# A fused conditioned projection and feed-forward block: merged matrices with the sign made in place on GpSimd, all engine orders rewritten, x and y laid out per batch

### What is the reference?

```python
output = einsum('bsi,oi->bso', x, W) + b
sign = 2 * mask - 1
h = output + einsum('bsi,bio->bso', x, sign) * coeff[:, None, None]
up, gate = h @ W_up.T, silu(h @ W_gate.T)        # 512 -> 1376
return x + (gate * up) @ W_down.T                # 1376 -> 512
```

### What was edited?

Batches 4 to 7 keep their merged matrices. GpSimd now turns the mask into the sign within the mask's own buffer (`sign_in_place`), and VectorE forms coeff * sign + W from that and from w directly; W - coeff and its buffer are gone. The order of all calls on all five instruction streams is written out anew: masks are loaded in the order 0, 2, 1, 4, 3, and so on; batch 4 is projected before the first gate product, 5 and 6 back to back; the first product of chunk c + 1 stands ahead of the last two of chunk c for many chunks; the first of the down products is cut into ten pieces (`down_first`), two of which stand inside the stage before. 14 instead of 8 warm-up matmuls are issued. The bias is loaded first. x is held and loaded as [partition, batch, k, token], one contiguous 2 KB piece for each partition and batch, and the output gets buffers of its own.

```diff
+M_TYPE = (4, 5, 6, 7)
...
-        xT = at("xT", [P, KT, B * S], o_x)
+        xT = at("xT", [P, B, KT, S], o_x)
...
-        w_minus_c = at("w_minus_c", [P, 2, 2, D], o_act + 9 * 4096)
+        y = [at(f"y{n}", [P, TH], o_ft + 26624 + 2048 * n if n < 7 else o_bias) for n in range(8)]
...
+            load_bias()
             load_x(0)
-            for k in range(KT):
-                load_w(k)
+            load_w(0)
+            load_w(2)
+            load_w(1)
+            load_coeff()
+            load_w(3)
             load_x(1)
+            load_gate(0)
             load_mask(0)
+            load_x(4)
+            load_gate(1)
             load_x(2)
-            load_mask(1)
-            sp.dma_start(bias[:, :], b_d.partition_broadcast(P)).then_inc(s_bias_in, 16)
-            sp.dma_start(coeff[:, :], coeff_d.partition_broadcast(P)).then_inc(s_coeff_in, 16)
             load_x(3)
             load_mask(2)
-            load_gate(0)
+            load_mask(1)
+            load_mask(4)
             load_mask(3)
...
-            def less_c(b):
-                for i in range(2):
-                    if b > BH:
-                        pool.wait_ge(s_m[i], b - BH)
-                    nc.gpsimd.tensor_scalar(w_minus_c[:, i, :, :], w[:, 2 * i:2 * i + 2, :], neg_c[:, b:b + 1], None,
-                                            ALU.add).then_inc(s_wc[i], 1)
...
+            def sign_in_place(b, i):
+                pool.wait_ge(s_mask_in[b % 2][i], 16 * (b // 2 + 1))
+                tiles = mask[:, b % 2, 2 * i:2 * i + 2, :]
+                nc.gpsimd.tensor_scalar(tiles.bitcast(f32), tiles, 2.0, -1.0, ALU.mult, ALU.add).then_inc(s_sg[b % 2][i], 1)
...
+            clear_warm()
+            clear_zeros()
+            make_ident()
+            split_w(2)
+            make_sign(0, 1)
+            make_sign(2, 1)
+            make_sign(1, 1)
+            sign_in_place(4, 0)
+            sign_in_place(4, 1)
+            make_sign(3, 1)
+            sign_in_place(5, 0)
+            sign_in_place(5, 1)
+            sign_in_place(6, 0)
+            sign_in_place(6, 1)
+            sign_in_place(7, 0)
+            sign_in_place(7, 1)
+            s1(0)
...
             def make_m(b, i):
-                v.wait_ge(s_mask_in[b % 2][i], 16 * (b // 2 + 1))
-                v.wait_ge(s_wc[i], b - BH + 1)
-                tiles = mask[:, b % 2, 2 * i:2 * i + 2, :]
-                nc.vector.scalar_tensor_tensor(out=tiles.bitcast(f32), in0=tiles, scalar=two_c[:, b:b + 1],
-                                               in1=w_minus_c[:, i, :, :], op0=ALU.mult, op1=ALU.add).then_inc(s_m[i], 1)
+                v.wait_ge(s_sg[b % 2][i], nth(b))
+                v.wait_ge(s_coeff_in, 16)
+                for k in (2 * i, 2 * i + 1):
+                    v.wait_ge(s_w_in[k], 16)
+                tiles = mask[:, b % 2, 2 * i:2 * i + 2, :].bitcast(f32)
+                nc.vector.scalar_tensor_tensor(out=tiles, in0=tiles, scalar=coeff[:, b:b + 1],
+                                               in1=w[:, 2 * i:2 * i + 2, :], op0=ALU.mult, op1=ALU.add).then_inc(s_m[b % 2][i], 1)
...
+            split_w(0)
+            split_x(0)
+            split_w(1)
+            make_sign(0, 0)
+            split_w(3)
+            split_x(1)
+            add_bias(0)
+            split_x(2)
+            make_sign(2, 0)
+            split_x(3)
+            split_x(4)
+            add_sign(0)
+            make_sign(1, 0)
+            add_bias(1)
+            add_bias(2)
+            make_m(4, 0)
+            add_sign(1)
+            make_sign(3, 0)
+            m_low(4, 0)
+            make_m(4, 1)
+            split_hT(0)
+            add_bias(3)
+            add_sign(2)
+            split_hT(1)
+            add_sign(3)
+            make_m(5, 0)
+            m_low(4, 1)
+            m_low(5, 0)
+            evacuate_h(4)
+            split_hT(2)
+            split_hT(3)
+            make_m(5, 1)
+            gate_lo(2)
+            split_x(5)
+            make_m(6, 0)
+            t_sums(4)
+            gate_lo(3)
+            m_low(6, 0)
+            make_m(6, 1)
+            m_low(5, 1)
+            gate_lo(4)
+            split_x(6)
+            evacuate_h(5)
+            m_low(6, 1)
+            gate_lo(5)
+            t_low(4)
+            evacuate_h(6)
+            make_m(7, 0)
+            make_m(7, 1)
+            t_sums(5)
+            gate_lo(6)
+            m_low(7, 0)
+            gate_lo(7)
+            t_low(5)
+            split_x(7)
+            m_low(7, 1)
+            t_sums(6)
+            evacuate_h(7)
+            gate_lo(8)
+            gate_lo(9)
+            t_low(6)
+            t_sums(7)
+            gate_lo(10)
+            weights_lo(0)
+            t_low(7)
+            up_a(0)
+            weights_lo(1)
+            up_b(0)
...
+            def down_first(i, p):
+                out = d_a[i][:, :]
+                pe.wait_ge(s_dfhi, 1)
+                pe.wait_ge(s_af0hi, p + 1)
+                pe.wait_ge(s_silu_a, C)
+                mm(out, df_hi[0][:, p, i, :], af_hi[0][:, p, :], start=(p == 0))
+                pe.wait_ge(s_af0lo, p + 1)
+                mm(out, df_hi[0][:, p, i, :], af_lo[0][:, p, :])
+                pe.wait_ge(s_dflo, 1)
+                last = mm(out, df_lo[0][:, p, i, :], af_hi[0][:, p, :])
+                if p == NP - 1:
+                    last.then_inc(s_q, 1)
+
+            def down(n, i):
+                s, out, first = n % 2, (None, d_a, d_b, d_e, d_b, d_c, d_b)[n][i], n == 3
...
+            warm_up(14)
+            project_w(0)
+            project_w(1)
+            project_sign(0)
+            project_w(2)
+            transpose_h(0)
+            project_sign(1)
+            project_sign(2)
+            project_w(3)
+            transpose_h(1)
+            project_sign(3)
+            transpose_h(2)
+            transpose_h(3)
+            project(4)
+            p1_early(0)
+            transpose_h(4)
+            p1_late(0)
+            p1_early(1)
+            p1_late(1)
+            p2(0)
+            p1(2)
+            p2(1)
+            p1(3)
+            p2(2)
+            project(5)
+            project(6)
+            transpose_h(5)
+            p1(4)
+            p2(3)
+            p1(5)
+            p2(4)
+            transpose_h(6)
+            p1(6)
+            p2(5)
+            p1(7)
+            project(7)
+            p2(6)
+            transpose_h(7)
+            p1(8)
+            p2(7)
+            p1(9)
+            p2(8)
+            p1(10)
+            p2(9)
+            p2(10)
+            p6(0)
+            p7(0)
+            p5(0)
+            p4(0)
+            p3(0)
+            p6(1)
+            p7(1)
+            p5(1)
+            p6(2)
+            p4(1)
+            p3(1)
+            p7(2)
+            p5(2)
+            p4(2)
+            p3(2)
+            p6(3)
+            p7(3)
+            p5(3)
...
+            down_first(0, 0)
+            p6(7)
+            p7(7)
+            p5(7)
+            p4(7)
+            p3(7)
+            p6(8)
+            p7(8)
+            p5(8)
+            p4(8)
+            p3(8)
+            down_first(0, 1)
+            p6(9)
+            p7(9)
+            p5(9)
+            p4(9)
+            p6(10)
+            p3(9)
+            p7(10)
+            p5(10)
+            p4(10)
+            p3(10)
+            down_first(1, 0)
+            down_first(0, 2)
+            down_first(0, 3)
+            down_first(0, 4)
+            down_first(1, 1)
+            down_first(1, 2)
+            down_first(1, 3)
+            down_first(1, 4)
+            down(1, 0)
+            down(1, 1)
+            last_chunk(0, 0, 0)
+            last_chunk(1, 1, 0)
+            down(2, 0)
+            down(2, 1)
...
```

More of the change, by code:

```diff
@@ L235, in _ @@
+            load_raw(3)
+            load_raw(4)
+            load_raw(5)
+            load_raw(6)
+            load_raw(7)
+            load_raw(8)
+            load_raw(9)
+            load_raw(10)
+            store(0, 0, 0)
+            store(1, 1, 0)
+            store(2, 2, 1)
+            store(3, 3, 1)
+            store(4, 2, 0)
+            store(5, 3, 0)
+            store(6, 0, 1)
+            store(7, 1, 1)
             sp.wait_ge(s_stored, 16 * 8)
@@ L239, in _ @@
         def _(pool):
[L240 to L250, removed]
@@ new lines, in _ @@
+            s3(0)
+            s4(0)
+            s3(1)
+            s1(1)
+            s2(1)
+            s4(1)
+            s1(2)
+            s3(2)
+            s2(2)
+            s4(2)
+            s1(3)
+            s3(3)
+            s2(3)
+            s1(4)
+            s4(3)
+            s2(4)
+            s4(4)
+            s3(4)
+            s1(5)
+            s2(5)
+            ds(0)
+            s3(5)
+            s4(5)
+            s1(6)
+            s3(6)
+            s2(6)
+            s4(6)
@@ L304, in _, with load_tables @@
+            s3(7)
+            s1(7)
+            s2(7)
+            s1(8)
+            s4(7)
+            s2(8)
```

(277 more changed lines are left out.)

712 lines of the change are left out of this document (303 added, 409 removed).

### What did one profiled run look like?

One profiled execution on the slowest core, in us unless ns is written; L12 is line 12 of the kernel. 1 busy time (PEld: TensorE's weight loads), 2 busy tenths in 40 slices (PEclk: granted clock), 3 DMA queues, 4 the chain that ended last, 5 costly groups with the idle time before them and its releaser, 6 DMA issues.

```text
span 234.5 us, 2447 instructions
## 1 busy us (share of the span) xinstructions
PE 206.2 (88%) x876; PEld 164.4 (70%) x876; DVE 171.2 (73%) x177; ACT 111.9 (48%) x150; POOL 99.2 (42%) x71
## 2 busy tenths in 40 slices
PE   6799769996969696998998989989769998999994
PEld 4488558774756575886886868868548877888883
DVE  1645747999998855468587785888956999889621
ACT  3513255585748276256552565546415482655000
POOL 2231687783804923158556665598503600000000
PEclk9799997999999997999999999999979999999999
DMA  4999882525216007921322122200000002001212
GB/s 131 351 367 388 284 285 76 176 93 189 85 47 222 0 0 242 395 77 50 91 89 66 36 80 89 89 4 1 0 0 0 0 3 89 0 0 58 79 45 89
DMA packets 11868, 25.59 MB, mean 109 GB/s; under 512 B 1104, under 2 KB 5200, under 8 KB 11728
## 3 DMA queue, kind: packets, MB, share of 16 engines
q1 hardware_dynamic: 11856, 25.44, 31.7%
HBM read 23.33 MB, written 2.10 MB: 108 GB/s over the span
## 4 chain that ended last, share of the span: by engine, by line
PE 61%; DVE 20%; ACT 8%; issue 6%; DMA 2%; SPq 1%; DVEq 0%; ACTq 0%
PE q L753 49%; DVE af_lo L695 2%; DMA w<-w_dram 2%; DVE act L607 2%; DVE act L614 2%; ACT m_hi L349 2%; PE q L807 2%; PE q L766 2%; DVE q L592 2%; PE q L760 2%; PE q L763 2%; PE q L796 1%; DVE ld_lo L711 1%; DVE ft_lo L577 1%; DVE w_lo L582 1%
## 5 line engine op out<-in xcount | busy, mean ns | idle before, releaser
L753 PE MATMUL q<-ft_hi,w_hi 128*128 128x512 f32 x110 | 36.0, 409 | 9.4 <-DVE q L592 7.1
L753 PE MATMUL q<-ft_lo,w_hi 128*128 128x512 f32 x110 | 35.1, 401 | 0.0
L753 PE MATMUL q<-ft_hi,w_lo 128*128 128x512 f32 x110 | 34.8, 398 | 0.0
L753 PEld LDWEIGHTS q<-ft_hi,w_hi 128*128 128x128 f32 x110 | 20.9, 195 | 16.0 <-DVE q L592 9.2
L256 POOL TENSOR_SCALAR w_minus_c<-w,neg_c 128x1024 f32<-128x1024 f32 x8 | 26.3, 3292 | 9.0 <-DVE mask L542 8.2
L267 POOL TENSOR_TENSOR s_raw<-s_raw 128x256 f32<-128x256 f32 x11 | 11.2, 1020 | 43.6 <-DMA s_raw<-gate_up_dram 43.6
L753 PEld LDWEIGHTS q<-ft_lo,w_hi 128*128 128x128 f32 x110 | 21.6, 196 | 4.7
L753 PEld LDWEIGHTS q<-ft_hi,w_lo 128*128 128x128 f32 x110 | 21.3, 194 | 4.6
L394 ACT ACTIVATE silu_b<-q 128x512 f32<-128x512 f32 x11 | 6.6, 598 | 30.8 <-PE q L753 30.8
L582 DVE TENSOR_TENSOR w_lo<-s_raw,w_hi 128x1280 fp32r<-128x1280 f32 x11 | 18.9, 1722 | 2.2 <-ACT w_hi L379 2.2
L607 DVE TENSOR_TENSOR act<-silu_b,c 128x512 f32<-128x512 f32 x11 | 10.6, 962 | 11.9 <-ACT silu_b L394 11.9
(11 more groups left out here) (110 smaller groups left out, 430.6 us busy)
## 6 DMA issues: line engine op xcount, KB each, us to landing
mask<-mask_dram SPq DMA_DIRECT2D x16, 512.0 KB, 5.8
s_raw<-gate_up_dram SPq DMA_DIRECT2D x11, 512.0 KB, 3.3
g_raw<-gate_up_dram SPq DMA_DIRECT2D x11, 256.0 KB, 4.1
d_raw<-down_dram SPq DMA_DIRECT2D x1, 2816.0 KB, 11.2
xT<-xT_dram SPq DMA_DIRECT2D x8, 256.0 KB, 6.1
yT_dram<-xT SPq DMA_DIRECT2D x8, 256.0 KB, 2.1
w<-w_dram SPq DMA_DIRECT2D x4, 256.0 KB, 5.1
bias<-b_dram SPq DMA_DIRECT2D x1, 256.0 KB, 9.3
```

Of the source, the lines that this page charges most:

```text
L753: return nc.tensor.matmul(out, stationary, moving, start=start, stop=True, skip_group_check=True)
```

### What were the times without the change?

| what | value |
|---|---|
| median of 3 runs | 235.45 us |
| the profiled execution: its time, its span | 236.26 us, 234.5 us |
| PE busy, matmuls | 206.2 us, 876 instructions |
| DVE, ACT, POOL busy | 171.2, 111.9, 99.2 us |
| PE busy in 0 to 40 us, DVE busy in the same | 32.6 of 40, 20.9 of 40 us |
| granted PE clock in 0 to 20, 20 to 40, 40 to 60 us | 0.91, 0.91, 1.00 |
| first projection matmul starts at | 8.77 us |
| share of the chain that ended last: PE, DVE, ACT, issue | 61%, 20%, 8%, 6% |

### Faster or slower?

Faster: a run takes 5.6% less time than it did.

| | before | after |
|---|---|---|
| median of 4 runs each | 236.18 us (235.18 to 237.94) | 224.97 us (222.54 to 226.69) |
| ratio | 1 | 0.944 (95% interval 0.932 to 0.955) |
| profiled execution: span | 234.5 us | 224.9 us |
| PE, DVE, POOL busy | 206.2, 171.2, 99.2 us | 206.3, 164.9, 76.8 us |

The medians are 11.2 us apart; the ratio of 0.944 stands for 13.3 us. Two of the four runs of after, the profiled one (226.69 us) and one of 226.34 us, lie over 1.5% above the fastest (222.54 us, span 220.7 us), and the ratios in this document leave such runs out.

A forecast was written before the change was run, and what follows sets the result against it. The prediction took TensorE to bound the kernel almost everywhere, with VectorE the limit up to about 90 us. Gains of 6 + 2.5 + 3 = 11.5 us take 235.45 to 224 us, 216 to 233 in 8 of 10 cases.

The forecast's parts named there:

- What bounds the kernel: Whole kernel: TensorE bounds it almost everywhere, busy 206.2 of 234.5 us; VectorE limits projections and gate products up to about 90 us.
- 2.5 us for it: Product matmuls: the next chunk's first product ahead of the last two takes away 2 to 3 us of waits.
- The step that failed first: Change to the down stage: pieces of the first down product fill TensorE's idle time there, about 3 us gained.
- The first term: Projections and gate products: merged matrices made earlier, in VectorE's idle time, start the products near 83 us, about 6 us gained.
- The longer warm-up: Kernel start: more warm-up matmuls spare perhaps 1 us of low clock; loading the bias ahead of x takes about that back.
- GpSimd's saving: Ahead of the products: GpSimd drops 26.3 us of W minus coeff for 8 signs of 1.05 us, 8.4 us in all.
- The strongest way to the other side: First stage: late masks and signs, or signs costing 3.3 us, end it 4 us later, about 239 us; slower by over 1%: 0.10.

### Why was the prediction right, and where its steps were not?

The forecast was 224 us (216 to 233), from 235.45, so 11.5 us gained; the measured time is 224.97 us, from 236.18, and 13.3 us by the ratio. The sum came out. Its terms did not: they miss in opposite directions, and that they cancel is in part luck.

**What bounds the kernel** was right. TensorE's busy time stayed at 206.2 and 206.3 us, and the whole gain is waiting taken away, 28.3 to 18.6 us of idle time.

**The main cause of the measured gain is the chunk stage**, the stretch of the 330 up and gate products: 8.8 of the 9.6 us by which the two profiled spans differ, 86.7 to 77.9 us. The prediction had 2.5 us for it, though its own numbers set 77 us of products beside a stage of 87. With everything from its first product on put back to the old order the ratio was 0.984 instead of 0.944: about 9.5 of the 13.3 us are gone. Three things make it up:

- The longest wait. At the end of the chunks of the old order, TensorE waited 3.52 us for an addition of VectorE, and the next matmuls ran at the lower clock. The cause is a collision: VectorE's tensor_tensor instructions with both operands in SBUF took 1.72, 3.14 and 2.52 us beside GpSimd's sums of the down weights, and 0.69, 1.48 and 0.69 us with these sums cut to almost nothing, which leaves out their work; that kernel took 230.5 us instead of 236.3, and its chunk stage 5.2 us less. The Trainium skill, page "GPSIMD Engine Reference", section "8. Key points", says that GpSimd shares its SBUF interfaces with VectorE and that VectorE's instructions with two SBUF inputs contend for them. By that rule, the trace agrees: beside the same sum an instruction with one operand from PSUM kept its 0.68 us. The new order spreads the sums over the chunks, and only one of the three that run there still holds TensorE up, by 1.05 us (VectorE's low part of the weights took 3.30 us beside it instead of 1.48). So about 4 of the 5.2 us are gained here; the fourth sum collides further on, ahead of a wait of 2.43 us.
- The four waits of 0.8 to 1.0 us, 3.6 us together, one for every second chunk, where TensorE stood until VectorE had added into q. With the new order on all engines, but the next chunk's first product not ahead of the last products of its chunk, the stage took 80.4 us; with it ahead, 77.9. So this interleaving is worth 2.5 us, which is the size the prediction gave it. It covers the waits that the new VectorE order makes, ahead of other products than before; those of before had gone with the order of the other engines, which no run isolates. They look like collisions too: two subtractions of VectorE ahead of each took 1.11 and 1.04 us beside GpSimd's sums of the chunk's weights, 1.24 and 1.04 at the third, and 0.69 each at 170.10 and 170.89 us, where GpSimd stood idle. That makes about 0.8 us of the 0.84 to 0.96:

```profile
122.33 1.11 DVE L614 TENSOR_TENSOR act<-act 128x512 f32<-128x512 f32 x1
122.86 1.19 POOL L268 TENSOR_TENSOR s_raw<-s_raw 128x256 f32<-128x256 f32 x1
123.54 1.04 DVE L620 TENSOR_TENSOR act<-act 128x512 f32<-128x512 f32 x1
```

- The start of the stage. In before it followed a wait of 2.33 us and ran its first ten matmuls at about half the clock, some 1.7 us more; in after no wait stands ahead of it.

Waits, the matmuls behind them and those at the low clock together make TensorE 11.8 us late in this stage in before and 1.6 us in after. Less the 1.4 us of six matmuls that after runs here and not later, that is the gain of 8.8 us.

**The step that failed first** is "3.5 us of TensorE's idle time between 160 and 180 us ... are filled by the pieces of the first down product". That idle time was not at the change to the down stage at all. It was the wait of 3.52 us before 172.25 us, in the last chunk, with twelve of its matmuls behind it; and the first down matmul, at 176.7 us, followed the last chunk without a wait. A window's sum had been read as a place. The pieces gave nothing: from the last chunk to the end, after takes 59.3 us and before 57.8, though after has six matmuls (1.4 us) fewer there. In the kernel with the new order here and the old one ahead of the chunks, which kept full clock behind the wait, it is 57.8 us too, so 1.5 us of the 59.3 are the clock. After waits 2.43 us before 180.47 us for the low part of the last chunk, which stands behind another subtraction of VectorE, stretched from 2.82 to 5.58 us by GpSimd's fourth sum, where before waited 1.03 us in this stage:

```profile
173.27 3.27 POOL L355 TENSOR_TENSOR d_raw<-d_raw 128x1280 f32<-128x1280 f32 x1 [22.10 <-DVE df_lo L859]
...
173.65 5.58 DVE L866 TENSOR_TENSOR af_lo<-t,af_hi 128x2560 fp32r<-128x2560 f32 x1
...
179.15 1.21 DVE L876 TENSOR_TENSOR la_lo<-act,la_hi 128x1024 fp32r<-128x1024 f32 x1
```

**The first term, "about 6 us" from a first product at 83 us instead of 90**, was the right mechanism with the wrong size: 87.7 us, so 2.3. VectorE did fill TensorE's hole between 60 and 80 us (15.2 to 19.3 us busy). The walk through the order left out what is ahead of it: waits of 3.05 us for the last quarter of w and of 2.83 us for the third transposition's operand, and then a clock of 0.62 of full speed between 36 and 45 us. In the kernel with the same calls up to that point but the old ones behind, the clock there was 1.00 and the first product came at 85.2 us, 4.8 earlier than in before; so the term lies between 2.3 and 4.8 us, depending on the clock. With 85.2 us for this stage, 77.9 for the chunks and 57.8 for the rest the sum is 220.9 us, beside 220.7 us, the span of the fastest run: 4.8 and 8.8 us are the gain that the ratio shows (an estimate from three traces). The longer warm-up, which was to spare 1 us of the low clock, shows nothing: the granted clock over the first 20 us was 0.91 before and after. The start itself was not worth mending: with the last quarter of w split first, TensorE reached the sign of batch 1 at 26.13 us; in a kernel that kept the wait it did so at the same time, and in the trace of after at 25.68.

**GpSimd's saving was no gain by itself**, as the prediction half saw. With the sign in place put alone into the kernel before, the ratio was 1.003 (0.995 to 1.010), and the first product of the chunks came at 92.35 us instead of 90.0. The signs cost 1.60 us each on average in after and not 1.05.

**The strongest way to the other side** (masks and signs that come late, or signs that cost GpSimd 3.3 us each, and so a first stage 4 us longer and a time of 239 us) did not happen: GpSimd did wait 20.5 us for masks, but TensorE waited for its signs only twice, 0.47 and 0.45 us, and not 4 us.

**What stays open.** The halves don't add up. Putting back the order from the first chunk product on costs about 9.5 us by the ratios, and putting back the order ahead of it 9.6, together 5.8 more than the 13.3 gained. Most of it is seen: with the late half old, the collisions grew from a wait of 3.52 to one of 7.17 us, as three sums followed each other closely there; and with the early half old, the first product came at 92.2 us and not at 90.0. These 2.2 us go with the sign in place in the old order: the kernel before with that alone shows them too (92.35 us), with the same longer wait near 60 us (1.68 and 1.69 us, 0.80 in before). That kernel has the old layout of x, and the one with the early half old has the new layout, so the layout shows no gain in the old order, as far as two traces with different clocks can tell. What the layout gives in the new order, what the output's own buffers give, and what the order of VectorE alone gives in the chunk stage was not run.

### What carries over to other kernels?

When an idle time is to be filled, find the instruction that ended it, not the window that it is in. Here the wait was put down to a place 4.5 us behind the one where it stood. Before reordering a stage by hand, compare each VectorE instruction's duration with its own mean: one that took 2 to 5 times as long had a GpSimd instruction beside it here, and moving that one to where VectorE has slack, or where it reads PSUM, is worth more than its idle time shows. Where each engine works through a written order, let independent work of the next chunk stand ahead of a product that waits for another engine, and expect a saving ahead of a DMA-bound point to be given back there.

### What was not expected of the hardware?

- A VectorE tensor_tensor with two SBUF operands that starts beside a GpSimd tensor_tensor does hardly anything until that has ended. The end of the GpSimd instruction and what VectorE needed beyond it: 159.92 us and 0.55 (0.69 alone), 163.07 and 1.34 (1.47 alone), 176.54 and 2.69 (2.82 alone). It is a turn taken whole, not a rate shared, and in the cases here the one that started first had it. Where VectorE started first, by 0.01 us, GpSimd's sum stood instead: it took 5.63 us in before, against 2.96 alone, and ended 2.81 us after VectorE's subtraction. VectorE's next instruction then stood until that sum was done (3.44 us, 0.68 to 0.73 in other places):

```profile
179.77 2.83 DVE L695 TENSOR_TENSOR af_lo<-act,af_hi 128x2560 fp32r<-128x2560 f32 x1
179.78 5.63 POOL L301 TENSOR_TENSOR d_raw<-d_raw 128x1280 f32<-128x1280 f32 x1 [10.86 <-DVE df_lo L700]
182.51 3.44 DVE L711 TENSOR_TENSOR ld_lo<-d_raw,ld_hi 128x512 fp32r<-128x512 f32 x1
```

- GpSimd's sign in its own buffer took 1.04 us at best in after, as it did to another buffer (1.05), but 1.57 to 2.41 us at other times, with VectorE at work beside it; hence the mean of 1.60. What stood beside each was not taken apart.
- The clock's fall costs as much as a short wait: the granted clock over 160 to 180 us was 0.91 in before, and after the wait of 3.52 us, 12 matmuls took 4.5 us instead of 2.7.
